# A routed-expert block on one core: reordering without diagonal matrices, and the first three tiles' weights by transfer

### Which function is being tuned?

```python
h = _layernorm(x) * (1 + ca) + sa
x = x + ga * _L0_attn_ref(h, ...)      # W_in, scan s = s*decay + B_p*xt, W_out, layer norm
h = _layernorm(x) * (1 + cb) + sb
logits = (h @ gate_w + gate_b) / TEMP
gate_probs = softmax(logits, kept where in the top 2)
e = gelu(h @ w1[e] + b1[e]) @ w2[e] + b2[e]
out = sum over the 2 experts of gate_probs * e
x = x + gb * (layer norm of out * ln_g + ln_b)
```

### Which lines change?

The weights of tiles 0 to 2 are brought into `w1_now` by three transfers that the sync engine issues ahead of the first tile loads. The last four slots are combined as the others are, by ScalarE and VectorE; diagonal matrices, their products and the warming ahead of them go. The feed-forward gains (`affine_rows`) and residual additions move from GpSimd to VectorE, the additions to tiles 20 to 27. ScalarE issues the last pair load. In the front, `make_x1(2)` moves ahead of `scan(3)`, `make_x1(3)` ahead of the weights' place, TensorE and ScalarE take chunk 3's turn and `make_hT(3)` later, and the last gate product goes to another PSUM bank, so that layer 2 of tile 0 no longer waits for the last logits.

```diff
-AFFINE_AT = 25
-RESIDUAL_AT = AFFINE_AT + 2
+RESIDUAL_AT = 20
-        ps_logit = [ps_h[1]] * (CHUNKS - 1) + [ps_y[0]]
+        ps_logit = [ps_h[1]] * (CHUNKS - 1) + [ps_rank]
 # sync engine
             sp.wait_ge(s_table, 1)
+            _, first_weights = nc.values_load_multi_w_load_instructions(
+                tile_table[0:1, 0:AHEAD, 1], engines=[mybir.EngineType.SP], min_val=0, max_val=(E - 1) * N_W,
...
+            for t, w in enumerate(first_weights):
+                sp.dma_start(w1_now[:, t], w_flat[:, bass.ds(w + W1, F + FB)]).then_inc(s_w1_first[t], 16)
             load_some(STAGE_START[0], STAGE_END[0], range(2))
...
-            for h in range(SLOTS // TWO):
-                load_pairs((GS + SLOTS) // TWO + h)
+            load_pairs((GS + SLOTS) // TWO)
 # GpSimd
-                if t == AFFINE_AT:
-                    pool.wait_ge(s_gates, 2)
-                    affine_row(1, LN_G, ffn_g)
-                if t == AFFINE_AT + 1:
-                    affine_row(1, LN_B, ffn_b)
-                    pool.wait_ge(s_rowb, 3)
-                if RESIDUAL_AT <= t < RESIDUAL_AT + ALL_SLOTS // TWO:
-                    second_residual(t - RESIDUAL_AT)
 # ScalarE
-            make_hT(3)
             make_rows(1)
             make_variance(2)
+            make_hT(3)
...
-            for t in range(SLOTS):
-                n = LAST_SLOT + t
-                for k in range(TOP):
-                    ins = nc.scalar.activation(shares[:, t, k], ident[:], ACT.Copy, scale=prob[:, k, n:n + 1])
-            ins.then_inc(s_shares, 1)
+            act.wait_ge(s_back[2], 16 * (BACK_BY[2] - BACK_BY[1]))
+            n = slice(ALL_SLOTS - TWO, ALL_SLOTS)
+            nc.scalar.dma_start(pair[:, n], returned_slots[:, n]).then_inc(s_pair[ALL_SLOTS // TWO - 1], 16)
+            for h in range((GS + SLOTS) // TWO, ALL_SLOTS // TWO):
+                for n in range(h * TWO, (h + 1) * TWO):
+                    first_share(n)
 # VectorE
                 weights[t] = weights_of_next(t, 1)[0]
+                if t < AHEAD:
+                    return
                 after(dve, s_gelu, 2 * (t - U + 1))
...
+            make_x1(2)
             scan(3)
-            make_x1(2)
...
-            copy_weights(0)
-            copy_weights(1)
             make_x1(3)
-            copy_weights(2)
+            for t in range(AHEAD):
+                copy_weights(t)
...
                 expert_step(t)
+                if t == (GATE_TURN + 1) * U + 1:
+                    affine_rows()
+                if RESIDUAL_AT <= t < RESIDUAL_AT + ALL_SLOTS // TWO:
+                    second_residual(t - RESIDUAL_AT)
                 combine_beside(t)
...
-                dve.wait_ge(s_comb_pe, h - LAST_SLOT // TWO + 1)
+                for n in range(h * TWO, (h + 1) * TWO):
+                    combine(n)
 # TensorE
             x1_turn(1, 8)
+            gate_product(1)
             w_in_product(2)
-            gate_product(1)
             h2_turn(1, 2)
             rank_product(1)
-            xn_turn(3, 4)
             turn_back(1)
             w_out_product(2, 2)
+            xn_turn(3)
             w_in_product(3)
...
             layer1(0, 1)
-            pe.wait_ge(s_logits, CHUNKS)
             layer2(0, 0)
...
-            keep_clock(ps_rank, WARM_LAST)
-            pe.wait_ge(s_shares, 1)
-            keep_clock(ps_rank, WARM_TILES)
-            for h in range(SLOTS // TWO):
-                pe.wait_ge(s_pair[(GS + SLOTS) // TWO + h], 16)
-                for t in range(h * TWO, (h + 1) * TWO):
-                    for k in range(TOP):
-                        ins = nc.tensor.matmul(ps_last[h][:, (t % TWO) * D:(t % TWO + 1) * D], shares[:, t, k],
-                                               pair[:, LAST_SLOT + t, k], start=(k == 0), stop=(k == TOP - 1))
-                ins.then_inc(s_comb_pe, 1)
```

More of the change, by code:

```diff
@@ L40 @@
 ALL_SLOTS = CHUNKS * SLOTS
-LAST_SLOT = ALL_SLOTS - SLOTS
 TWO = 2
@@ L69 @@
 WARM_TILES = 5
-WARM_LAST = 16
 ROW = P + 16
@@ L168, in adaln_block @@
         ones_r = sb("ones_r", [P, P], F32R)
-        shares = sb("shares", [P, SLOTS, TOP, P])
         warm_sb = sb("warm_sb", [P, WARM_COLS], mybir.dt.bfloat16)
@@ L274, in adaln_block @@
         ps_h2 = [ps_h[2]] * (CHUNKS - 1) + [ps_rank]
[L276 to L283, removed]
         g_rows = [[ps[:, b * D:(b + 1) * D] for b in range(BATCHES)] for ps in (ps_h[2], ps_rank)]
@@ L354, in adaln_block @@
         s_rank = sem("rank_product")
+        s_ranked = sem("rank_product_read")
         s_place = sem("places_ready")
@@ L361, in adaln_block @@
         s_w1 = sem("w1_now_copied")
+        s_w1_first = [sem(f"w1_now_loaded_{t}") for t in range(AHEAD)]
         s_turned = sem("tile_turned")
@@ L370, in adaln_block @@
         s_comb = sem("pair_combined")
-        s_shares = sem("share_diagonals_ready")
-        s_comb_pe = sem("pairs_combined_in_psum")
         s_ystats = sem("y_statistics_ready")
@@ L500, in _ @@
             sp.wait_ge(s_table, 1)
+            _, first_weights = nc.values_load_multi_w_load_instructions(
+                tile_table[0:1, 0:AHEAD, 1], engines=[mybir.EngineType.SP], min_val=0, max_val=(E - 1) * N_W,
+                skip_runtime_bounds_check_because="the table holds expert * N_W with expert below E, worked out from "
+                                                  "counts that the number of tokens bounds")
+            for t, w in enumerate(first_weights):
+                sp.dma_start(w1_now[:, t], w_flat[:, bass.ds(w + W1, F + FB)]).then_inc(s_w1_first[t], 16)
             load_some(STAGE_START[0], STAGE_END[0], range(2))
@@ L562, in _ @@
             nc.gpsimd.memset(pad_row[:, P:P + 1].bitcast(U32), NOWHERE).then_inc(s_pad, 1)
[L564 to L568, removed]
             def first_residual(c):
@@ L573, in first_residual @@
                                         ALU.add).then_inc(s_res1, 1)
[L575 to L578, removed]
             nc.gpsimd.affine_select(out=before[:], in_=ones[:], compare_op=ALU.is_gt, fill=0.0, base=0,
@@ L629, in _ @@
             pool.wait_ge(s_bmix, 1)
-            affine_row(0, BETA, mix_b)
+            nc.gpsimd.tensor_tensor(mix_b[:], gates[:, 0], row[:, BETA * D:(BETA + 1) * D].unsqueeze(1).to_broadcast(
+                [P, BATCHES, D]), ALU.mult).then_inc(s_rowb, 1)
             pool.wait_ge(s_rowb, 1)
@@ L1051, in rank_pages @@
                 step(nc.vector.tensor_tensor(over[:], total, holes[:, c], ALU.subtract))
-                nc.vector.tensor_tensor(rank_e[:], running[:, 1:], by_pair(inside[:]), ALU.add)
+                nc.vector.tensor_tensor(rank_e[:], running[:, 1:], by_pair(inside[:]), ALU.add).then_inc(s_ranked, 1)
                 step(nc.vector.tensor_tensor(more[:], over[:].unsqueeze(2).to_broadcast([P, E, MOST]),
@@ L1193, in y_statistics, with affine_rows, second_residual @@
             def y_statistics(n):
-                if n < LAST_SLOT:
-                    dve.wait_ge(s_comb, n + 1)
-                nc.vector.bn_stats(y_stats[:, n], combined(n)).then_inc(s_ystats, 1)
+                dve.wait_ge(s_comb, n + 1)
+                nc.vector.bn_stats(y_stats[:, n], y[:, n]).then_inc(s_ystats, 1)
+            def affine_rows():
+                dve.wait_ge(s_gates, 2)
+                for vec, dst in ((LN_G, ffn_g), (LN_B, ffn_b)):
+                    nc.vector.tensor_tensor(dst[:], gates[:, 1], row[:, vec * D:(vec + 1) * D].unsqueeze(1).to_broadcast(
+                        [P, BATCHES, D]), ALU.mult).then_inc(s_rowb, 1)
+            def second_residual(h):
+                dve.wait_ge(s_rowb, 3)
+                c, n = h * TWO // SLOTS, slice(h * TWO, (h + 1) * TWO)
+                dve.wait_ge(s_x1n, c + 1)
+                nc.vector.tensor_tensor(x_sb[:, n], x_sb[:, n], on_slots(ffn_b, c, TWO), ALU.add).then_inc(s_res2, 1)
             def combine_beside(t):
@@ L1218, in centre @@
                 dve.wait_ge(s_mom[NORM_OUT], n // TWO + 1)
-                nc.vector.scalar_tensor_tensor(yg[:, n], combined(n), y_moments[:, n, 0:1], ffn_g[:, n // GS],
+                nc.vector.scalar_tensor_tensor(yg[:, n], y[:, n], y_moments[:, n, 0:1], ffn_g[:, n // GS],
                                                ALU.subtract, ALU.mult).then_inc(s_yg, 1)
@@ L1334, in _, with combine_half @@
                 expert_step(t)
+                if t == (GATE_TURN + 1) * U + 1:
+                    affine_rows()
+                if RESIDUAL_AT <= t < RESIDUAL_AT + ALL_SLOTS // TWO:
+                    second_residual(t - RESIDUAL_AT)
                 combine_beside(t)
             dve.wait_ge(s_res2, ALL_SLOTS // TWO)
-            def take_half(h):
-                dve.wait_ge(s_comb_pe, h - LAST_SLOT // TWO + 1)
+            def combine_half(h):
+                for n in range(h * TWO, (h + 1) * TWO):
+                    combine(n)
                 for n in range(h * TWO, (h + 1) * TWO):
@@ L1359, in _ @@
             for h in range((GS + SLOTS) // TWO, ALL_SLOTS // TWO):
```

(11 more changed lines are left out.)

### What does the profiler show before the change?

One profiled execution on the slowest core, in us unless ns is written; L12 is line 12 of the kernel. 1 busy time (PEld: TensorE's weight loads), 2 busy tenths in 40 slices (PEclk: granted clock), 3 DMA queues, 4 the chain that ended last, 5 costly groups with the idle time before them and its releaser, 6 DMA issues.

```text
span 160.9 us, 4032 instructions
## 1 busy us (share of the span) xinstructions
PE 135.6 (84%) x995; PEld 122.6 (76%) x995; DVE 113.6 (71%) x524; ACT 101.5 (63%) x322; POOL 91.2 (57%) x129
## 2 busy tenths in 40 slices
PE   7999489775997679699999998999999999694370
PEld 5767269563885558599999997999999999693360
DVE  2879478999928879888898345454445469999654
ACT  5450868839532956668676765777777799596210
POOL 8403900057657503577737777777778799966000
PEclk9999969997589999689999999999999999999755
DMA  5999999601211130123322415233321953400631
GB/s 142 270 329 301 308 407 415 205 18 55 71 39 60 59 73 0 55 89 94 92 58 77 110 57 129 81 97 86 107 76 55 255 144 90 128 11 2 195 130 67
DMA packets 20949, 20.26 MB, mean 126 GB/s; under 512 B 2226, under 2 KB 17717, under 8 KB 20928
## 3 DMA queue, kind: packets, MB, share of 16 engines
q1 hardware_dynamic: 18656, 15.55, 32.7%
q0 software_dynamic: 2272, 4.46, 8.2%
HBM read 11.62 MB, written 8.84 MB: 127 GB/s over the span
## 4 chain that ended last, share of the span: by engine, by line
PE 55%; DVE 22%; issue 9%; ACT 5%; DMA 5%; DVEq 1%; POOL 1%; POOLq 0%; ACTq 0%
PE ps_y L1551 19%; PE ps_h L1539 18%; PE ps_y L1415 3%; PE ps_t L1529 3%; DVE mixed L1190 3%; PE ps_h L1614 2%; DVE stats L851 2%; ACT xn L672 2%; DMA send<-returned 2%; DVE x_sb L971 2%; PE ps_h L1444 1%; DMA cols<-in_columns 1%; DMA returned<-y_tiles,back 1%; PE ps_y L1428 1%; DVE moments L856 1%
## 5 line engine op out<-in xcount | busy, mean ns | idle before, releaser
L786 ACT ACTIVATE hid<-ps_h,w_now 128x128 f32<-128x128 f32 x156 | 44.6, 369 | 6.0 <-PE ps_h L1539 4.8
L604 POOL DMA_INDIRECT sorted_rows<-send,place_u x32 | 31.7, 989 | 28.5 <-DVE place_u L1080 18.2
L612 POOL DMA_INDIRECT returned<-y_tiles,back x39 | 39.1, 1003 | 12.2 <-issue 8.2
L1551 PE MATMUL ps_y<-w_all,hid 128*128 x312 | 42.2, 280 | 1.4 <-ACT hid L786 1.4
L1539 PE MATMUL ps_h<-tile_T,w_now 128*128 128x128 f32 x312 | 41.9, 278 | 0.0
L1551 PEld LDWEIGHTS ps_y<-w_all,hid 128*128 128x128 f32 x312 | 38.7, 195 | 1.7 <-issue 1.6
L1539 PEld LDWEIGHTS ps_h<-tile_T,w_now 128*128 128x128 f32 x312 | 38.7, 195 | 0.0
L1172 DVE TENSOR_TENSOR y_tiles<-ps_y,w_all 128x128 f32<-128x128 f32 x39 | 11.2, 286 | 19.1 <-PE ps_y L1551 19.1
L1183 DVE COPY w_now<-w_all 128x516 f32 x39 | 18.4, 471 | 6.8 <-issue 5.5
L777 ACT ACTIVATE tile_T<-ps_t 128x128 f32<-128x128 f32 x39 | 10.9, 279 | 14.7 <-PE ps_t L1529 14.2
L1529 PE MATMUL ps_t<-ident,tile_in 128*128 128x128 f32 x39 | 11.1, 284 | 2.2 <-DMA tile_in<-sorted_rows 1.3
(11 more groups left out here) (216 smaller groups left out, 242.1 us busy)
## 6 DMA issues: line engine op xcount, KB each, us to landing
w_all<-in_weights SPq DMA_DIRECT2D x1, 4112.0 KB, 26.1
sorted_rows<-pad_row SPq DMA_DIRECT2D x1, 2808.0 KB, 15.3
tile_in<-sorted_rows SPq DMA_DIRECT2D x39, 72.0 KB
send<-returned SPq DMA_DIRECT2D x8, 256.0 KB, 3.5
x_sb<-in_x SPq DMA_DIRECT2D x4, 256.0 KB, 5.8
out<-xn SPq DMA_DIRECT2D x3, 256.0 KB, 3.5
returned<-y_tiles,back POOLq DMA_INDIRECT x39, 2.3
w_all<-in_b SPq DMA_DIRECT2D x1, 512.0 KB, 16.6
```

The source lines that it names most:

```text
L604: nc.gpsimd.indirect_dma_start(sorted_rows, bass.IndirectOffsetOnAxis(ap=place_u[:, c, k, t:t + 1], axis=0), send[:, c * SLOTS + t, k], No ...
L612: nc.gpsimd.indirect_dma_start(returned, bass.IndirectOffsetOnAxis(ap=back[:, t:t + 1], axis=0), y_tiles[:, t], None, bounds_check=PLACES ...
L786: ins = nc.scalar.activation(hid[:, k % 2, fb * P:(fb + 1) * P], ps_h[2 * (k % 2) + h][:, i * P:(i + 1) * P], ACT.Gelu, bias=w1_now[:, k % ...
L1551: ins = nc.tensor.matmul(ps_y[k % 2][:, 0:D], hid[:, k % 2, fb * P:(fb + 1) * P], w_flat[:, bass.ds(w + (W2 + fb * D), D)], start=(fb == 0 ...
```

### How long did it take before?

| | us |
|---|---|
| median of 3 runs (lowest, highest) | 165.21 (165.11, 165.67) |
| the profiled execution's own time | 162.7 |
| its span | 160.9 |
| busy: PE, DVE, ACT, POOL | 135.6, 113.6, 101.5, 91.2 |

### Did it help?

New time over old: 0.9861, so faster.

The changed kernel takes 163.11 us, the median of 20 runs (160.73 to 166.55), against 164.81 us (162.71 to 165.96) for the kernel before in 20 runs. The ratio is 0.9861, 95% interval [0.9824, 0.9899], so about 2.3 us are gained. Busy times went from 135.6 to 129.5 us on PE, 113.6 to 113.9 on DVE, 101.5 to 100.4 on ACT and 91.2 to 83.3 on POOL.

A forecast was written before the change was run, and what follows sets the result against it. A VectorE, TensorE and ScalarE chain bounds the front, TensorE 66 to 131 us, then the last scatter, pair load and combination in a row. Gains 2.3 + 1.6 + 0.7 = 4.6 us off 165.21 give 160.6 us, range 157.8 to 163.6.

The forecast's parts named there:

- Front: Before the expert tiles: weight copies as sync-engine transfers, layer 2's wait gone and chunk 2's residual earlier gain 2.3 us.
- the whole 1.5 us as free: Front: weight copies between chunk 2's scan and the last chunk's residual, made transfers, leave 1.5 us of VectorE free.
- The removed wait of layer 2: Front: tile 0's layer 2, at 66.02, no longer waits for the last logits; VectorE's chain limits TensorE's lead.
- Before the end: At the last scatters: residual additions off GpSimd speed VectorE's pair combinations and end TensorE's 1.31 us wait; about 1.6 us.
- VectorE had slack for these additions: Before the end: from tile 20 on VectorE has slack for the residual additions moved from GpSimd.
- The end: Pair landing to VectorE's last result: four combinations replace diagonal products, 6.75 us to about 6.0, a gain of 0.7 us.
- the landing of the pairs as given: End: the 0.7 us gain was counted only from the pair landing at 152.06 to VectorE's last result at 158.81.
- The rival, weight transfers that hold up the first tile: Sync-engine queue: three 264 KB transfers delay the first tile by 4 us, giving about 166.9 us; chance of slower 0.09.

### Why the prediction had the direction right and the size at double

The prediction was 160.6 us, 4.6 us below the kernel before, from three terms: 2.3 us in the front, 1.6 before the last scatter and 0.7 behind the landing of the last pairs. Measured were 163.11 us and a ratio of 0.9861 [0.9824, 0.9899], about 2.3 us, close to the upper end of the range (163.6). Whoever calls two kernels the same within 2% would call these the same, an outcome to which the prediction gave 0.05.

The main cause of the gain is that work left the engines on the path: the weight copies left VectorE in the front (0.87 us at its last list of places, from which GpSimd scatters the last chunk's rows), and the additions left GpSimd, where they had slowed VectorE's combinations (0.97 us at the last scatter). The main causes of the missing half are three costs that the sum put at nothing: register loads that stayed on VectorE, scatters on GpSimd that the moved additions lengthen, and a last pair load that became about 1 us slower. All marks below count from GpSimd's first scatter of routed rows, up to which the programs are the same.

- **Front, forecast 2.3 us, measured 1.57 at VectorE's last list of places (48.95 to 47.38 us).** That the weight copies stood ahead of the last chunk's residual was right: the gap there went from 1.51 to 0.04 us. The step that failed is taking the whole 1.5 us as free. VectorE still loads the three weight offsets into registers and stands 0.91 us for it a little later. With the copies alone put back the list came 0.87 us later than in a run whose front was otherwise the same, at a like clock. The new order alone moved it by 0.70 us, of which 0.41 were there already at the residual; the clock behind that was not the same (1.00 against 0.93), so that 0.87 and 0.70 make up the 1.57 is in part luck. The removed wait of layer 2 showed as forecast: TensorE ran it at 65.08 us of the profile, just ahead of the last logits, and at 70.50 it stood 1.03 us for VectorE. What this wait is worth by itself was not tried.
- **Before the end, forecast 1.6 us, measured 0.97 from the last list to the last scatter (64.40 to 63.43 us).** That the additions on GpSimd slow VectorE's pair combinations and make TensorE wait was right. Two combinations took 1.55 us and now take 0.59, and TensorE's wait for a tile went from 1.31 to 0.17 us; with the additions alone put back on GpSimd they took 1.58, TensorE waited 1.69 us, the last scatter came 0.97 us later, and the kernel took 163.67 us, ratio 0.9959 [0.9912, 1.0006] to before. The Trainium skill, SBUF — State Buffer, under "SBUF: two separate sides", says that a VectorE operation with two inputs in SBUF and a GpSimd operation that reads SBUF lock one pair of ports against each other for a whole instruction. The trace agrees that they slow each other, but not in detail: two combinations grew by 0.96 and 0.99 us beside one addition of 0.78 and 0.79 us on GpSimd, and with the additions put back the first of the two was stretched to 0.85 us although it began 0.63 us ahead of its addition. The step that failed is that VectorE had slack for these additions at no cost. Beside them four of GpSimd's scatters took 1.04 to 1.24 us in place of 0.98, and the 25th scatter started 38.05 us after the last list, against 37.66 before and 37.63 with the additions put back. The sync engine loads tile 31 only when the results of the first 25 tiles are back, so TensorE stood 1.15 us there, against 0.37 with the additions put back, and turned that tile 0.46 us later. Of the 1.52 us by which the old wait shrank between these two runs (1.69 to 0.17), this leaves 1.06, near the 0.97 that reach the last scatter.
- **The end, forecast 0.7 us, measured 0.67 as far as the forecast looked, less 1.0 that it left out.** From the first use of the last pairs to the start of VectorE's last operation it went from 6.14 to 5.47 us. The step that failed is that the prediction took the landing of the pairs as given, while the change also moved one of the two loads to ScalarE's queue. They now run at the same time and the output stores start sooner behind them: the first half is in use after 4.03 us in place of 3.04. With that load alone put back on the sync engine's queue it was 3.12 us again. The kernel then took 161.97 us, ratio 0.9869 [0.9797, 0.9941], which overlaps with that of the change itself, so the loss is shown in the traces and not in the time. The Trainium skill, DMA: Bandwidth & Descriptors, under "Issuing engines are not separate DMA queues", says that transfers of different issuing engines run on the same 16 DMA engines and interleave; the trace agrees as far as it goes: the first half came later, at 4.03 to 4.50 us in four traces with two queues, against 2.93 to 3.12 in three with one. Whether the shared engines or the earlier stores do it was not tried.
- **The rival, weight transfers that hold up the first tile, did not come.** They landed 2.4 to 2.9 us after their issue, at about 60 us, and the first layer 1 ran at 62.29. The first tile's rows were asked for at 59.42, after GpSimd's last scatter of the first two chunks at 56.26; counted from the first scatter that is 23.94 us, against 24.80 before. The 4 us of this rival came from no row.

Four traces with a clock of 0.72 over the 12 us from the first scatter (behind that 1.00 in three of them and 0.93 in before's) split the gain at the last scatter. The new order alone brings it from 113.35 to 112.99 us, the transfers of the weights with layer 2's removed wait to 111.78, and the moved additions to 110.81, together 2.54. Behind it the wait for the last pairs takes 1.18 us back, 0.99 of it from the issue of their load on, and the shorter combination gives 0.67; that leaves the 2.03 us at VectorE's last operation.

What stays open is how firm the weights' part is: in the pair of traces that differ in the copies alone, at a clock of 0.57 and 0.58, 0.29 of the 0.87 us were left at the last scatter. The times are too coarse to decide. With the copies put back the ratio to before was 0.9953 [0.9902, 1.0005], with the additions put back 0.9959 [0.9912, 1.0006]; they lie about 1.5 and 1.6 us behind the changed kernel, and together that is more than the whole gain, so the parts cannot be added up from the times.

### What carries over to other kernels?

Work that is taken off an engine is worth its whole gap only if everything around it goes too; the register loads that served a copy may stay. An engine with idle time is not a free place either: the additions on VectorE lengthened scatters on GpSimd, 0.4 us in all by the 25th. Before a gain ahead of a chain is counted to the end, look for the next waits that an earlier engine will reach, here a wait for 25 results that did not show in the profile before. And what else starts beside a transfer on the path that sets the end belongs into the sum: in these runs a second queue went with a first half that came 1 us later.

### What did the runs show of the hardware?

The granted clock in the front differs from execution to execution of the same instructions. Between 20 and 36 us it was 0.89 in the profile of before and 0.70 in that of the change, although the programs differ only from about 35 us on, and the first scatter behind it came 1.99 us later, nearly the whole gain. Over seven profiles this holds: with a clock of 0.86 to 0.89 in that stretch the first scatter came at 33.49 to 33.80 us (three profiles), with 0.68 to 0.79 at 35.06 to 36.68 (four). From 36 to 48 us it was between 0.57 and 0.72 over seven profiles. Two profiles with equal spans could therefore belong to kernels 2 us apart, and only marks counted from a common point, between traces with a like clock, showed the parts.

VectorE and GpSimd slow each other in both directions. Two pair combinations on VectorE took 1.55 and 1.58 us beside a residual addition on GpSimd and 0.59 without one; in the changed kernel a scatter on GpSimd took 0.98 us, and 1.04 to 1.24 where such an addition on VectorE began within 0.13 us of it.
